# A long-convolution block on one core: another prologue, with the coefficients c joined last

### Which function is being tuned?

```python
dtA = exp(log_dt)[:, None] * A
K = C * (jnp.exp(dtA) - 1.0) / A                     # C: 2 x 128 x 64, complex
vand = jnp.exp(dtA[:, :, None] * jnp.arange(L))
k = 2.0 * jnp.einsum('chn,hnl->chl', K, vand).real
# forward half of channel 0, flipped half of channel 1; k1 (x) k2 applied by FFT
y = conv(group_norm(x), k1, k2) + D * group_norm(x)
return x + y
```

### What does the change do?

The product with c leaves GpSimd: VectorE first makes (exp(dtA) - 1) / A with the products `b`, `e`, `f`, and multiplies by c last. `srcs` holds every source twice, so that one turn gives all 128 partitions; the first part's angles, exponents and the real factors of k are read by VectorE from PSUM, where ScalarE had copied them. ScalarE doubles the k sources, takes the mean of unit 1 early, and squares x about the mean over all partitions, which TensorE sums first. On TensorE the exchange and a statistics sum come before the turns of the k sources, and the filler matmuls are smaller. GpSimd makes the first xl before the residuals. Cut to its core:

```diff
-        srcs = sb("srcs", [P, 14, N], where=gen)
+        srcs = sb("srcs", [P, 14, 2, N], where=gen)
...
+        def first_rows(rows):
+            bank, col = first_place(rows.start)
+            return p_first[:, bank, col:col + 2 * PART].rearrange("p (a h) -> p a h", a=2)
...
         def of_part(rows, c, e):
-            return turned[:, rows, PART * c:PART * c + PART].unsqueeze(1).to_broadcast([P, e, 2, PART])
+            of = turned[:, rows, PART * c:PART * c + PART] if c or rows.start >= 10 else first_rows(rows)
+            return of.unsqueeze(1).to_broadcast([P, e, 2, PART])
... GpSimd
-            after(tt(k[2], k[0], k[1], ALU.add))
-            pool.wait_ge(s_tau, 1)
-            pool.wait_ge(s_c, 16)
-            after(tt(kc[:, 0], c_re, both(a_re), ALU.mult), tt(kc[:, 1], c_im, both(a_im), ALU.mult),
-                  tt(kc[:, 2], c_re, both(a_im), ALU.mult), tt(kc[:, 3], c_im, both(a_re), ALU.mult))
-            after(tt(kc[:, 4], kc[:, 0], kc[:, 1], ALU.add), tt(kc[:, 5], kc[:, 2], kc[:, 3], ALU.subtract))
+            pool.tensor_tensor(kw[:, 2, :], kw[:, 0, :], kw[:, 1, :], ALU.add).then_inc(s_k, 1)
...
             for i in range(3):
                 angles(1, i)
+            low(0)
+            low(1)
             pool.wait_ge(s_kturn, 1)
-            for n in range(3):
-                split(n)
+            residual(0)
+            low(2)
+            residual(1)
+            residual(2)
             newton(1)
... ScalarE
             unit_mean(0)
-            act.wait_ge(s_first, 1)
-            for half in range(2):
-                act.activation(turned[N * half:N * half + N, 0:6, 0:PART], p_first[:, 0:6, :], ACT.Copy
-                               ).then_inc(s_firsted, 1)
+            unit_mean(1)
...
+            act.wait_ge(stat_ps, 1)
+            act.activation(negm[:, 0, :], st_ps[:, 0:4].rearrange("p (u s) -> p u s", s=2)[:, :, 0], ACT.Copy,
+                           scale=-1.0).then_inc(negm_done, 1)
+            act.wait_ge(negm_done, 1)
+            unit_squares(0)
             act.wait_ge(s_dconst, 4)
             for i in range(3):
                 sines(0, i)
-            unit_squares(0)
             for i in range(3):
                 moduli(0, i)
-            unit_mean(1)
             unit_squares(1)
...
+            for kind in range(2):
+                doubled(kind)
             act.wait_ge(s_first, 2)
-            for kind in range(2):
-                rows = slice(6 + 4 * kind, 10 + 4 * kind)
-                turned_rows(rows, slice(0, PART), p_first[:, rows, :], s_firsted)
-            deviation(0)
+            act.activation(turned[:, 10:14, 0:PART], p_first[:, 0, 6 * PART:10 * PART].rearrange("p (r h) -> p r h", h=PART),
+                           ACT.Copy).then_inc(s_firsted, 1)
             root(0)
...
-            split(0)
             act.wait_ge(s_kturn, 1)
...
+            split(0)
             split(1)
... TensorE
             def keep_clock_up(n):
                 for _ in range(n):
-                    pe.matmul(y_ps[:, 1, :], ident[:, :], turned[:, 0:4, :].rearrange("p r h -> p (r h)"),
-                              start=True, stop=True)
+                    pe.matmul(y_ps[:, 1, 0:2 * (P - PART)], ident[:, :], turned[:, 0:2, PART:P], start=True, stop=True)
...
+            mean_sum(0)
+            exchange(0)
+            dev_sum(0)
             pe.wait_ge(s_ksrc, 2)
+            pe.wait_ge(s_kdup, 2)
             for r in range(6, 14):
                 ins = turn_first(r)
             ins.then_inc(s_first, 1)
-            exchange(0)
-            mean_sum(0)
-            dev_sum(0)
             mode_sums(0)
... VectorE
-            dve.scalar_tensor_tensor(k4, sinh2[:, :], -2.0, ep[:, :], ALU.mult, ALU.mult)
-            chain(dve.tensor_tensor(k5, ep[:, :], sin1[:, :], ALU.mult))
-            dve.tensor_tensor(k4, k4, em[:, :], ALU.add)
-            chain(dve.scalar_tensor_tensor(k5, k5, 2.0, rden, ALU.mult, ALU.mult))
-            dve.wait_ge(s_k, 7)
-            chain(dve.scalar_tensor_tensor(k4, k4, 2.0, rden, ALU.mult, ALU.mult))
-            dve.tensor_tensor(kc[:, 1], kc[:, 5], both(k5), ALU.mult)
-            dve.tensor_tensor(kc[:, 3], kc[:, 4], both(k5), ALU.mult)
-            dve.tensor_tensor(kc[:, 0], kc[:, 4], both(k4), ALU.mult)
-            chain(dve.tensor_tensor(kc[:, 2], kc[:, 5], both(k4), ALU.mult))
+            dve.scalar_tensor_tensor(e_re, sinh2[:, :], -2.0, ep[:, :], ALU.mult, ALU.mult)
+            chain(dve.tensor_tensor(e_im, ep[:, :], sin1[:, :], ALU.mult))
+            dve.tensor_tensor(p1, e_im, b_im, ALU.mult)
+            chain(dve.tensor_tensor(e_re, e_re, em[:, :], ALU.add))
+            dve.tensor_tensor(p0, e_re, b_re, ALU.mult)
+            dve.tensor_tensor(f_im, e_im, b_re, ALU.mult)
+            chain(dve.tensor_tensor(w0, e_re, b_im, ALU.mult))
+            dve.tensor_tensor(f_re, p0, p1, ALU.add)
+            chain(dve.tensor_tensor(f_im, w0, f_im, ALU.subtract))
+            dve.wait_ge(s_c, 16)
...
+            dve.tensor_tensor(kc[:, 0], c_re, both(f_re), ALU.mult)
+            chain(dve.tensor_tensor(kc[:, 1], c_im, both(f_im), ALU.mult))
+            dve.tensor_tensor(kc[:, 2], c_re, both(f_im), ALU.mult)
...
-            dve.tensor_tensor(srcs[:, 6:10, :], part[0], part[1], ALU.add).then_inc(s_ksrc, 1)
-            dve.tensor_tensor(srcs[:, 10:14, :], part[2], part[3], ALU.subtract).then_inc(s_ksrc, 1)
+            dve.tensor_tensor(srcs[:, 6:10, 0, :], part[0], part[1], ALU.add).then_inc(s_ksrc, 1)
+            chain(dve.tensor_tensor(kc[:, 3], c_im, both(f_re), ALU.mult))
+            dve.tensor_tensor(srcs[:, 10:14, 0, :], part[2], part[3], ALU.subtract).then_inc(s_ksrc, 1)
```

More of the change, by code:

```diff
@@ L133, in conv_block @@
         wk = sb("wk", [P, 3, 2 * N], where=gen)
-        kw = sb("kw", [P, 6, 2 * N], where=gen)
-        kc = sb("kc", [P, 6, 2, 2 * N], where=gen)
+        kw = sb("kw", [P, 12, 2 * N], where=gen)
+        kc = sb("kc", [P, 4, 2, 2 * N], where=gen)
+        xz = sb("xz", [P, 2 * N], where=gen)
         gen.close()
@@ L141, in conv_block @@
         ldt = a_in[:, 4 * N:4 * N + 2]
-        xz = srcs[:, 4:6, :].rearrange("p a n -> p (a n)")
         genp = ExitStack()
-        p_turn = pb("p_turn", [N, 2, 512], where=genp)
-        p_kturn = pb("p_kturn", [N, 2, 512], where=genp)
+        p_turn = pb("p_turn", [P, 2, 512], where=genp)
+        p_kturn = pb("p_kturn", [P, 2, 512], where=genp)
         genp.close()
@@ L149, in conv_block @@
         genq = ExitStack()
-        p_first = pb("p_first", [N, 14, PART], where=genq)
+        p_first = pb("p_first", [P, 2, 512], where=genq)
         genq.close()
@@ L168, in conv_block @@
         s_ksrc = sem("k_sources_ready")
+        s_kdup = sem("k_sources_doubled")
         s_turn = sem("turned_in_psum")
@@ L171, in conv_block @@
         s_first = sem("first_turned_in_psum")
-        s_firsted = sem("first_turned_in_sbuf")
+        s_firsted = sem("first_k_imaginary_in_sbuf")
         s_kturn = sem("k_turned_in_psum")
@@ L242, in high, with first_place @@
             return table(osc, c, 0)
+        def first_place(r):
+            bank, k = (1, r - 6) if 6 <= r < 10 else (0, r if r < 6 else r - 4)
+            return bank, PART * k
+        def first_rows(rows):
+            bank, col = first_place(rows.start)
+            return p_first[:, bank, col:col + 2 * PART].rearrange("p (a h) -> p a h", a=2)
         def of_part(rows, c, e):
-            return turned[:, rows, PART * c:PART * c + PART].unsqueeze(1).to_broadcast([P, e, 2, PART])
+            of = turned[:, rows, PART * c:PART * c + PART] if c or rows.start >= 10 else first_rows(rows)
+            return of.unsqueeze(1).to_broadcast([P, e, 2, PART])
         def per_entry(cols):
@@ L359, in _ @@
             pool.tensor_copy(swap[:, N:P], ident[:, 0:N]).then_inc(s_const, 1)
[L361 to L367, removed]
             def tt(out, a, b, op):
                 return pool.tensor_tensor(out, a, b, op)
[L372 to L377, removed]
-            pool.wait_ge(s_sqr, 2)
-            after(tt(k[2], k[0], k[1], ALU.add))
-            pool.wait_ge(s_tau, 1)
-            pool.wait_ge(s_c, 16)
-            after(tt(kc[:, 0], c_re, both(a_re), ALU.mult), tt(kc[:, 1], c_im, both(a_im), ALU.mult),
-                  tt(kc[:, 2], c_re, both(a_im), ALU.mult), tt(kc[:, 3], c_im, both(a_re), ALU.mult))
-            after(tt(kc[:, 4], kc[:, 0], kc[:, 1], ALU.add), tt(kc[:, 5], kc[:, 2], kc[:, 3], ALU.subtract))
+            pool.wait_ge(s_sqr, 2)
+            pool.tensor_tensor(kw[:, 2, :], kw[:, 0, :], kw[:, 1, :], ALU.add).then_inc(s_k, 1)
             pool.wait_ge(s_dbc, 16)
@@ L414, in newton, with low @@
                                    U_SCALE, None, ALU.mult).then_inc(coef_done, 1)
-            def split(n):
+            def low(n):
                 if n >= PAIRS:
                     return
-                U, kk, b = n // 2, n // 4 % 4, n // 2 % 2
                 pool.wait_ge(xh_done, n + 1)
```

(158 more changed lines are left out.)

### Where does the old version spend its time?

One profiled execution on the slowest core, in us unless ns is written; L12 is line 12 of the kernel. 1 busy time (PEld: TensorE's weight loads), 2 busy tenths in 40 slices (PEclk: granted clock), 3 DMA queues, 4 the chain that ended last, 5 costly groups with the idle time before them and its releaser, 6 DMA issues.

```text
span 751.9 us, 17506 instructions
## 1 busy us (share of the span) xinstructions
PE 712.0 (95%) x6792; PEld 621.1 (83%) x6792; DVE 586.0 (78%) x1077; ACT 554.7 (74%) x724; POOL 608.9 (81%) x782
## 2 busy tenths in 40 slices
PE   1389999999999999999999999999999999999997
PEld 0268888888888888888888888888888888888886
DVE  8896889777977789687887779777896878775544
ACT  4899669966697767966799666976679667676651
POOL 3189998999789996999869997899959996877770
PEclk9999999999999999999999999999999999999999
DMA  8465675977668875878758776688758787755443
GB/s 318 157 170 182 223 270 168 320 246 245 206 232 278 276 226 176 280 239 268 237 185 281 253 236 219 229 280 262 233 184 272 234 281 231 230 163 169 137 142 117
DMA packets 134739, 170.15 MB, mean 226 GB/s; under 512 B 2944, under 2 KB 68736, under 8 KB 134656
## 3 DMA queue, kind: packets, MB, share of 16 engines
q1 hardware_dynamic: 134656, 169.03, 69.8%
HBM read 101.39 MB, written 67.63 MB: 225 GB/s over the span
## 4 chain that ended last, share of the span: by engine, by line
PE 74%; ACT 8%; DVE 6%; POOL 5%; issue 5%; DMA 1%; SPq 0%; ACTq 0%; POOLq 0%; DVEq 0%
PE y_ps L696 37%; PE z_ps L678 35%; ACT u_sb L558 2%; POOL xl L423 2%; ACT zh L573 2%; POOL t_sb L427 1%; DVE t_sb L829 1%; DVE zl L816 1%; ACT osc L521 1%; PE gen_ps L721 1%; POOL ang L370 1%; ACT L521 1%; ACT u_sb L496 1%; DMA W<-v_rows 0%; PE st_ps L656 0%
## 5 line engine op out<-in xcount | busy, mean ns | idle before, releaser
L696 PE MATMUL y_ps<-W,zh 128*128 128x256 f16 x2048 | 345.5, 273 | 5.0 <-DVE t_sb L829 4.6
L678 PE MATMUL z_ps<-W,xh 128*128 128x256 f16 x2048 | 345.9, 274 | 2.6 <-POOL xl L423 2.0
L423 POOL TENSOR_TENSOR xl<-u_sb,xh 128x1024 f16<-128x1024 f32 x128 | 273.7, 2139 | 22.0 <-ACT xh L565 22.0
L678 PE MATMUL z_ps<-W,xl 128*128 128x256 f16 x1024 | 279.4, 273 | 0.0
L816 DVE SCALAR_TENSOR_TENSOR zl<-z_ps,zh 128x512 f16<-128x512 f32 x256 | 164.5, 684 | 147.0 <-ACT zh L573 146.9
L696 PE MATMUL y_ps<-W,zl 128*128 128x256 f16 x1024 | 277.5, 271 | 0.0
L696 PEld LDWEIGHTS y_ps<-W,zh 128*128 128x128 f16 x2048 | 195.1, 96 | 37.0 <-DVE zl L816 5.9
L678 PEld LDWEIGHTS z_ps<-W,xh 128*128 128x128 f16 x2048 | 199.3, 98 | 29.4 <-issue 2.0
L573 ACT ACTIVATE zh<-z_ps 128x1024 f16<-128x1024 f32 x128 | 130.0, 1016 | 125.2 <-PE z_ps L678 125.2
L427 POOL TENSOR_SCALAR t_sb<-x_sb,t_coef 128x512 f32<-128x512 f32 x256 | 200.0, 791 | 0.0
L829 DVE SCALAR_TENSOR_TENSOR t_sb<-y_ps,y_bc,t_sb 128x512 f32<-128x512 f32 x256 | 180.4, 742 | 6.0 <-PE y_ps L696 4.9
(11 more groups left out here) (130 smaller groups left out, 395.2 us busy)
## 6 DMA issues: line engine op xcount, KB each, us to landing
x_sb<-in_x SPq DMA_DIRECT2D x64, 1024.0 KB, 5.5
out<-t_sb SPq DMA_DIRECT2D x63, 1024.0 KB, 5.5
W<-v_rows SPq DMA_DIRECT2D x31, 1032.0 KB, 8.6
out<-t_sb SPq DMA_DIRECT2D x2, 512.0 KB, 2.8
W<-v_rows SPq DMA_DIRECT2D x4, 129.0 KB, 3.1
W<-v_rows SPq DMA_DIRECT2D x1, 516.0 KB, 5.0
v_rows<-v SPq DMA_DIRECT2D x32, 16.0 KB
c_in<-in_coefs SPq DMA_DIRECT2D x1, 256.0 KB, 2.8
```

The costliest lines, as they stand in the source:

```text
L423: pool.tensor_tensor(xl[:, n % 4], u_sb[:, n % 4], xh[:, n % 4], ALU.subtract).then_inc(xl_done, 1)
L678: ins = pe.matmul(z_ps[:, n % 2, i, L * t:L * t + L], u[:, n % 4, 2 * i + s, t, :], W[:, g % 2, row + half, s:s + L], start=n_mm == 0, sto ...
L696: ins = pe.matmul(y_ps[:, i, L * s:L * s + L], z[:, n % 2, 2 * i + t, s, :], W[:, w, row + half, t:t + L], start=n_mm == 0, stop=n_mm == 5)
```

### What were the times without the change?

| what | value |
|---|---|
| median of 3 runs | 754.17 us |
| profiled execution, its own time | 753.67 us, span 751.9 us |
| TensorE busy | 712.0 us (95% of the span) |
| VectorE, ScalarE, GpSimd busy | 586.0, 554.7, 608.9 us |
| first matmul of the first product / of the second product | 42.05 / 51.42 us |
| TensorE busy 42.05 to 60 us, and 60 to 80 us | 15.88 of 17.95, 19.49 of 20.00 us |
| mean granted TensorE clock 42.05 to 60, other stretches to 700 us | 0.90, 1.00 |
| two z_ps<-W,xh matmuls at 46.97 / at 48.65 us | 0.38 / 0.63 us |

### Faster or slower?

Run time stayed within half a per cent, up by 0.34%.

The changed kernel takes 756.66 us (median of 8 runs, 756.49 to 757.18) against 753.98 us in the same comparison: 1.0034 of the time before, 95% interval 1.0026 to 1.0043. It is slower by 2.7 us, where 752.8 us with a range up to 754.9 was forecast.

What follows compares the result with a forecast made beforehand. TensorE, busy 95% of the span, was taken as the bound. Some 3 us back, against six more 0.3 us operations, and g_a's earlier release gave about 1.5 us, part perhaps lost to half clock: 752.8 us, range 751.2 to 754.9.

Steps and rivals of the forecast that it cites:

- the gain of some 1.4 us: Whole kernel: the second product's earlier start, a shift of about 1.5 us, was counted as time saved; forecast 752.8 us.
- What counts is the start of the second product, released by TensorE's own first products and by VectorE's zl.: TensorE, second product at 51.42 us before: its earlier start is the change's worth; two tied releasers, zl ending at 51.27.
- VectorE's stretch from the row scales to zl is left alone by the change.: VectorE from 35.65 to 51.27 us: works without a gap and stays unchanged, so the second product shifts with the row chain.
- relief from a slowdown of VectorE beside GpSimd at the c products: VectorE, 9.59 to about 14.4 us: less stretching and about 1 us less waiting give some 3 us back.
- The row chain is 1.5 us earlier.: VectorE's row chain: k sources near 25.0 us rather than 26.28, g_a 27.5 rather than 29.07; shift about 1.5 us.
- An earlier row chain lets W land earlier: W's landing ahead of the first product: assumed to come earlier with the rows; no size of its own stated.
- Half clock may cost up to 1.7 us where nothing hides it.: TensorE, first or second product: shorter filler matmuls leave some 3 us more idle; half clock then costs up to 1.7 us.
- The strongest way to the other side: longer k algebra cancels the gain, PSUM reads are dearer, and the half clock falls into the second product, 756.0 us.: VectorE's row chain and TensorE's second product: these three together give 756.0 us; slower as a whole had chance 0.11.

### Why was the prediction wrong?

The kernel is slower because, between 38 and 57 us, the change made two paths late, one by filler matmuls cut too short and one by two xl in a row on GpSimd, that both end at VectorE's reciprocal for the second group of channels, on which GpSimd's scale for that group and its next xl, and with them TensorE, hang. That reciprocal moved from 55.06 to 57.40 us, and the time from 753.98 to 756.66.

*The first path.* The filler matmuls ahead of the first product (matmuls without use for the result) were cut from 512 to 224 columns. TensorE then idled from 38.30 to 42.12 us (0.51 us before), and the first product ran at a granted clock of 0.50, that is 1.2 GHz, from 42.5 to 45.7: 4.5 us (42.12 to 46.59) instead of 2.83 in the profiled execution, and over 5 in two other kernels with the short filler. ScalarE's zh, its splits of two more pairs and the next zh stand behind it in order, then VectorE's zl and sums and the reciprocal. With the short filler alone put into the kernel before, the reciprocal came at 56.56 instead of 55.06 us, and the kernel took 756.05 us against 753.85.

*The second path.* GpSimd makes two xl in a row, 38.62 to 43.01 us. Three operations of VectorE, which take the whole turns off the angles of the next part, fall beside the second one. The second xl and the second of the three in the timeline of the kernel after, and the summary of the three (duration in ns, smallest, median, largest):

```profile
40.89 2.12 POOL L413 TENSOR_TENSOR xl<-u_sb,xh 128x1024 f16<-128x1024 f32 x1
...
40.92 2.37 DVE L849 TENSOR_SCALAR osc<-ang,phase 128x512 f32<-128x512 f32 x1
...
L849 DVE TENSOR_SCALAR osc<-ang,phase x3: 347/480/2371, 40.7 to 43.2; 128x512 f32<-128x512 f32 x2, 128x256 f32<-128x256 f32 x1
```

One of them took 2371 ns instead of 480: it began 0.03 us after GpSimd's xl and ended only after the xl had ended, at 43.01 us. The three took 3.04 us; they took 1.50 us again once the order was put back. Not every operation of VectorE is held up so: the four batch-norm statistics beside the first xl took 2.41 us, and 2.41 again at 48.25 us, with GpSimd idle for most of it. The Trainium skill, "SBUF — State Buffer", section "SBUF: two separate sides", says that VectorE and GpSimd share a port pair as an exclusive lock: a GpSimd operation, or a VectorE operation in a mode that uses two ports or with two inputs in SBUF, holds it for the whole instruction while the other blocks. The 2371 ns agree; in which mode that operation ran no run here shows.

So zl of pair 0 ended 0.82 us later, at 52.09, although the rows that VectorE computes ahead of it were 0.72 earlier (-0.72 + 1.54). TensorE, with the first product of pair 1 done at 49.4 us, idled but for one small sum until 52.24 and ran the second product at half clock: 4.47 us instead of the 2.8 of full clock. With long filler ahead of the first and of the second product, so that both ran at full clock while the two xl stayed in a row, the reciprocal came at 55.83 us. So of its 2.34 us, 0.77 are VectorE held up, and 1.57 are half clock.

On the clock the Trainium skill, "TensorE: Matmul & The Clock Gate", "Part 1: The HAM clock gate", names 1.2 GHz as the level of an engine that has been idle and 2.4 GHz as that of a busy one. The rows agree: both half-clock stretches of the kernel after (granted clock 0.50 and 0.56 on average) begin soon after 3.8 and about 2.9 us with next to no work.

*Each path hides the other.* The changed kernel took 757.01 us with GpSimd's old order alone put back (the second path repaired, the reciprocal at 57.41 by the first), 756.73 with the long filler ahead of the first product alone (the first path repaired, the reciprocal at 57.16 by the second), and 756.65 with more filler ahead of the second product alone: no gain in any. With the order and the long filler put back together it took 754.69 us, with the filler in both places 754.89. The kernel before took 754.05 and 753.85 us beside these. That the loss needs two repairs is what shows two paths. Where the last 0.6 us come from stays open.

The prediction failed in two ways: the two late paths, which its sum left out, cost 2.0 us (756.66 against 754.69 with both repaired), and the gain of some 1.4 us that it booked was not there (754.69 is 0.6 above the kernel before). Its steps, one by one:

- *What counts is the start of the second product, released by TensorE's own first products and by VectorE's zl.* Wrong, and the reason why no gain came. The chain of waits before ran elsewhere: W's landing, first product, ScalarE's zh, two splits of x, the next zh, VectorE's zl and sums, the reciprocal. With GpSimd's order and the long filler put back the second product began 0.7 us earlier than before the change (50.70 against 51.42 us), the reciprocal did not (55.20 against 55.06), and nothing was gained.
- *VectorE's stretch from the row scales to zl is left alone by the change.* Wrong: it grew from 15.6 to 17.2 us, by the 1.54 us that the moved xl held it up. The prediction had counted on relief from a slowdown of VectorE beside GpSimd at the c products (0.80 against 0.28 us for the same step) and not asked where the moved xl would fall.
- *The row chain is 1.5 us earlier.* Mis-sized: 0.72. The k sources ended at 25.52 us, 0.76 earlier rather than 1.3; and g_a, the first product that VectorE makes from the turned sources, followed 2.8 us behind them, as before, rather than 2.5, since the turns now stand behind an exchange and a sum. Reading PSUM instead of ScalarE's copies bought nothing here.
- *An earlier row chain lets W land earlier* (taken for granted). It did not: the store, which writes the rows to DRAM for W to be read back, went out 0.73 us earlier (35.10 against 35.83) and W's transfers 0.08 (38.29 against 38.37). The last part of the store took 2.1 us to land instead of 1.5, in all six kernels with the new prologue. In each of the six an 8 KB instruction transfer fell into the store, and into neither of the two kernels with the old prologue; the DMA view of the kernel after, 34.9 to 38.4 us (queue, kind: packets, MB, share):

```profile
q1 hardware_dynamic: 64, 0.07, 10.2%
q14 instruction: 1, 0.01, 1.0%
```

  That this transfer is the cause is argued from its place; no run isolates it.
- *Half clock may cost up to 1.7 us where nothing hides it.* The longer idle time came as named (3.82 us against 0.51 ahead of the first product), and so did the price: 1.6 us for the first product and 1.7 for the second, though 2.4 and 2.5 for the first product of two other kernels with the short filler. The weight was wrong: the sum left it out, slower had a chance of 0.11, and it happened in both places named.
- *The strongest way to the other side: longer k algebra cancels the gain, PSUM reads are dearer, and the half clock falls into the second product, 756.0 us.* The size came close, by one of its three reasons: the k sources were still 0.76 us earlier, g_a took 0.75 us from PSUM and 0.76 before, and only the half clock came. That it was close is in part luck.

### What carries over to other kernels?

Before an earlier start is booked as gain, follow the chain of waits past it to the next point where engines meet, and ask which other path arrives there at the same time. A repair that changes nothing may only have uncovered a second late path, so repairs are tried in pairs as well as alone. An operation moved on GpSimd must be looked up in VectorE's timeline at its new place. Filler matmuls that look like waste are part of the schedule: cut them only with the granted clock of the work behind them in view.

### What did the runs show of the hardware?

In the changed kernel with GpSimd's old order put back, the granted clock stood at 1.00 for 42 to 52 us although the first product took 5.20 us and its matmuls up to 421 ns instead of 273. The column showed nothing there; the durations of the matmuls do (a stretch, and the summary of a line, 42 to 66 us):

```profile
42.00:52.00 10.00, 8.27 (x53) 6.24 (x54) 9.69 (x18) 4.68 (x9) 6.98 (x5) 1.00 0.78 206
...
L683 PE MATMUL z_ps<-W,xh x64: 269/273/421, 42.0 to 64.5; 128*128 128x256 f16 x64
```

The short filler in the kernel before gave runs from 755.16 to 756.42 us, where those of the changed kernel with long filler in both places lay within 754.7 to 755.02. How much of the first product falls under half clock differed from one profiled execution to the next: with the short filler it took 4.28 us in the kernel before, 4.5 in the changed kernel, 5.20 with GpSimd's order put back and 5.31 with more filler ahead of the second product. The short filler itself took 2.45 us in the second and third of these and 1.30 in the other two.
